# FFN activations interleaved per token in chunk pairs; the hidden scaling on VectorE out of PSUM, its rounding on GpSimd; four left taps by way of ScalarE and GpSimd

### What does this kernel compute?

```python
def act_quant(x):
    scale = 127.0 / jnp.clip(jnp.max(jnp.abs(x), axis=-1, keepdims=True), 1e-05)
    return jnp.clip(jnp.round(x * scale), -128, 127) / scale

h = bit_linear(x, w1)                                # (8, 512, 256) -> (8, 512, 1024)
h = depthwise_conv1d(h.transpose(0, 2, 1), conv_w, conv_b)   # 3 taps along the tokens
h = jax.nn.silu(h.transpose(0, 2, 1))
return bit_linear(h, w2)                             # act_quant over the 1024, ternary w2
```

### What does the change do?

The activations of a chunk pair are stored interleaved, so that both values of a token stand side by side in `hid`. VectorE's maximum walks over them token by token, pair by pair. VectorE multiplies by the scale straight out of PSUM (the copy `hscale` is gone), and GpSimd rounds to float16, which also undoes the interleaving. The left taps of chunks 1, 3, 5 and 6 go by way of ScalarE and GpSimd, where it was 1 and 2. The orders of TensorE's, ScalarE's and GpSimd's `feed` are changed to suit. `AX_XY` is the reduction over the last two axes.

```diff
...
@@ -23,7 +24,7 @@
 QH = P // L
 SC = H // QH
 VC = HC - 1
-SIDE = (1, 2)
+SIDE = (1, 3, 5, 6)
 EMB_SCALE = 0.15
 LN_EPS = 1e-5
 QMAX = 127.0
@@ -170,6 +171,10 @@
         w1_raw = hid[:, 0, SC:HC, :].rearrange("p c t -> p (c t)")
         w2_raw = hid[:, 1, SC:HC, :].rearrange("p c t -> p (c t)")
 
+        def pair(r, q):
+
+            return hid[:, r, 2 * q:2 * q + 2, :].rearrange("p c t -> p (c t)").rearrange("p (t k) -> p t k", k=2)
+
         hid_q = [y_norm[:, :, :, :].rearrange("p r t d -> p (r t d)").bitcast(F16).rearrange("p (c t) -> p c t", t=T),
                  sb("hid_q", [P, HC, T], F16)[:, :, :]]
         o_copy = sb("o_copy", [P, TT, D], F32)
...
@@ -439,7 +443,7 @@
             def spread_scale(b, r):
 
                 pe.wait_ge(s["hs_chain"], 3 * b + 2)
-                wait(pe, s["hs_ready"], b)
+                wait(pe, s["scaled"], 4 * b)
                 for t in range(TT):
                     mm = nc.tensor.matmul(bank[5][:, t * P:(t + 1) * P],
                                           ht[:, r, 3, t:t + 1].broadcast_to([P, P]), ident, start=True, stop=True)
@@ -477,6 +481,12 @@
                 for c in range(2, 6):
                     if live[2]:
                         expand(i + 2, c)
+                if rows_left:
+                    turn_x(B - 1, 0)
+                    turn_x(B - 1, 1)
+                else:
+                    contract(i, par, 0)
+                    contract(i, par, 1)
                 if live[1]:
                     turn_top(i + 1)
                 if live[2]:
@@ -486,22 +496,16 @@
                 if live[2]:
                     expand(i + 2, 7)
                 if rows_left:
-                    turn_x(B - 1, 0)
-                    turn_x(B - 1, 1)
-                else:
+                    pe.wait_ge(s["xt_ready"], 2 * B)
                     contract(i, par, 0)
                     contract(i, par, 1)
+                contract(i, par, 2)
+                contract(i, par, 3)
                 for c in range(2):
                     if live[3]:
                         expand(i + 3, c)
                 if live[2]:
                     convolve(i + 2)
-                if rows_left:
-                    pe.wait_ge(s["xt_ready"], 2 * B)
-                    contract(i, par, 0)
-                    contract(i, par, 1)
-                contract(i, par, 2)
-                contract(i, par, 3)
 
 
             for half in range(2):
@@ -676,9 +680,9 @@
             def left_tap(b, r, c):
 
                 act.wait_ge(s["p_psum"], HC * b + c + 1)
-                if c == SIDE[0]:
-                    wait(act, s["side_added"], len(SIDE) * b)
-                nc.scalar.activation(side[:, SIDE.index(c), 1:T], bank[c % 4][:, 0:T - 1], ACT.Copy,
+                n = SIDE.index(c)
+                wait(act, s["side_added"], len(SIDE) * (b - 1) + n + 1)
+                nc.scalar.activation(side[:, n, 1:T], bank[c % 4][:, 0:T - 1], ACT.Copy,
                                      scale=cws[:, c, 0:1]).then_inc(s["side_ready"], 1)
 
             def middle_tap(b, r, c):
@@ -715,18 +719,12 @@
                 wait(act, s["hid_rounded"], 4 * (b - 2) + q + 1)
                 k = 2 * (q % 2)
                 n = min(2, VC - 2 * q)
-                nc.scalar.activation(hid[:, r, 2 * q:2 * q + n, :].rearrange("p c t -> p (c t)"),
-                                     pre[:, k:k + n, :].rearrange("p c t -> p (c t)"), ACT.Silu).then_inc(s["silu_ready"], 1)
+                dst = pair(r, q).rearrange("p t k -> p k t")
+                nc.scalar.activation(dst[:, 0:n, :], pre[:, k:k + n, :], ACT.Silu).then_inc(s["silu_ready"], 1)
                 if n == 1:
                     act.wait_ge(s["conv_psum"], b + 1)
-                    nc.scalar.activation(hid[:, r, VC, :], bank[VC % 4][:, :], ACT.Silu,
+                    nc.scalar.activation(dst[:, 1, :], bank[VC % 4][:, :], ACT.Silu,
                                          bias=cb[:, VC:HC]).then_inc(s["silu_ready"], 1)
-
-            def put_scale(b):
-
-                act.wait_ge(s["hs_psum"], b + 1)
-                wait(act, s["scaled"], 4 * b)
-                nc.scalar.activation(hscale[:, :], bank[5][:, :], ACT.Copy).then_inc(s["hs_ready"], 1)
 
             def feed(i, par, rows_left=False):
                 live = stages(i)
@@ -734,23 +732,25 @@
                     silu(i + 1, 1 - par, 3)
                 if live[2]:
                     taps(i + 2, par, 1)
-                if live[-1]:
-                    for t in range(TT):
-                        put_o(i - 1, 1 - par, t)
-                if live[2]:
                     silu(i + 2, par, 0)
                     taps(i + 2, par, 2)
-                    silu(i + 2, par, 1)
-                if live[1]:
-                    put_scale(i + 1)
-                if live[2]:
-                    taps(i + 2, par, 3)
-                    silu(i + 2, par, 2)
-                if live[3]:
-                    taps(i + 3, 1 - par, 0)
                 if rows_left:
                     put_xt(B - 1, 0)
                     put_xt(B - 1, 1)
+                else:
+                    put_o(i, par, 0)
+                    put_o(i, par, 1)
+                if live[2]:
+                    silu(i + 2, par, 1)
+                    taps(i + 2, par, 3)
+                    silu(i + 2, par, 2)
+                if rows_left:
+                    put_o(i, par, 0)
+                    put_o(i, par, 1)
+                put_o(i, par, 2)
+                put_o(i, par, 3)
+                if live[3]:
+                    taps(i + 3, 1 - par, 0)
 
 
             exponent(B - 1, 1, 0)
...
@@ -886,12 +883,14 @@
                 nc.gpsimd.tensor_tensor(pre[:, c % 4, 1:T], pre[:, c % 4, 1:T], side[:, SIDE.index(c), 1:T],
                                         ALU.add).then_inc(s["side_added"], 1)
 
-            def scale_hidden(b, r, q):
-
-                pool.wait_ge(s["hs_ready"], b + 1)
-                v = hid[:, r, 2 * q:2 * q + 2, :]
-                nc.gpsimd.tensor_tensor(v, v, hscale[:, :].unsqueeze(1).broadcast_to([P, 2, T]),
-                                        ALU.mult).then_inc(s["scaled"], 1)
+            def round_hidden(b, r, q):
+
+                pool.wait_ge(s["scaled"], 4 * b + q + 1)
+                if q == 0:
+                    wait(pool, s["o_psum"], TT * (b - 1))
+                pool.sem_inc(s["round_gate"], 1)
+                nc.gpsimd.tensor_scalar(hid_q[r][:, 2 * q:2 * q + 2, :], pair(r, q).rearrange("p t k -> p k t"), ROUND, ROUND,
+                                        ALU.add, ALU.subtract).then_inc(s["hid_rounded"], 1)
 
             def finish(b):
 
@@ -903,49 +902,41 @@
             def feed(i, par, rows_left=False):
 
                 live = stages(i)
-                for c in SIDE[:1]:
-                    if live[2]:
-                        add_side(i + 2, par, c)
-                if live[0]:
-                    scale_hidden(i, par, 3)
-                for c in SIDE[1:]:
-                    if live[2]:
-                        add_side(i + 2, par, c)
-                if live[-1]:
-                    finish(i - 1)
                 if rows_left:
                     low_part(B - 1)
+                if live[2]:
+                    for c in SIDE[:3]:
+                        add_side(i + 2, par, c)
                 if live[1]:
-                    for q in range(3):
-                        scale_hidden(i + 1, 1 - par, q)
+                    for q in range(HC // 2):
+                        round_hidden(i + 1, 1 - par, q)
+                if live[2]:
+                    add_side(i + 2, par, SIDE[3])
+                finish(i)
 
             attend(B - 3, 1)
 
             quantise(B - 3)
             root(B - 2)
             low_part(B - 3)
-            for c in SIDE:
+            for c in SIDE[:3]:
                 add_side(0, 0, c)
-
             quantise(B - 2)
             root(B - 1)
-            add_side(1, 1, SIDE[0])
+            add_side(0, 0, SIDE[3])
             low_part(B - 2)
-            for c in SIDE[1:]:
+            for c in SIDE[:3]:
                 add_side(1, 1, c)
-            for q in range(3):
-                scale_hidden(0, 0, q)
+            for q in range(HC // 2):
+                round_hidden(0, 0, q)
+            add_side(1, 1, SIDE[3])
             quantise(B - 1)
             feed(0, 0, rows_left=True)
             with pool.Fori(1, B - 4, 2) as i:
                 for k in range(2):
                     feed(i + k, 1 - k)
             feed(B - 3, 1)
-            scale_hidden(B - 2, 0, 3)
-            finish(B - 3)
-            scale_hidden(B - 1, 1, 2)
-            scale_hidden(B - 1, 1, 3)
-            finish(B - 2)
+            feed(B - 2, 0)
 
 
         @block.vector
@@ -1156,8 +1147,8 @@
 
                 dve.wait_ge(s["silu_ready"], 5 * b + 5)
                 wait(dve, s["top_psum"], b)
-                V.tensor_reduce(top[:, :], hid[:, r, :, :].rearrange("p c t -> p t c"), AX_X, ALU.max,
```

(60 more changed lines are left out.)

### Where does the old version spend its time?

One profiled execution on the slowest core, in us unless ns is written; L12 is line 12 of the kernel. 1 busy time (PEld: TensorE's weight loads), 2 busy tenths in 40 slices (PEclk: granted clock), 3 DMA queues, 4 the chain that ended last, 5 costly groups with the idle time before them and its releaser, 6 DMA issues.

```text
span 381.6 us, 4638 instructions
## 1 busy us (share of the span) xinstructions
PE 278.7 (73%) x1419; PEld 177.7 (47%) x1429; DVE 315.5 (83%) x461; ACT 201.9 (53%) x320; POOL 210.5 (55%) x143
## 2 busy tenths in 40 slices
PE   3654898788696969969776738859696677956355
PEld 2410665557484847656534214535352444524243
DVE  5678749787879696865398899999999999999894
ACT  3415135455564646958885736645666474764020
POOL 2005044285849393844344948496394946949290
PEclk9999999698989988997896958989898998989586
DMA  7200000000000000000000000010010101001103
GB/s 264 113 0 1 2 0 0 0 3 0 3 0 0 0 0 1 2 0 0 3 0 0 1 2 0 0 55 3 0 55 0 55 0 55 2 2 52 56 2 110
DMA packets 5569, 8.01 MB, mean 21 GB/s; under 512 B 576, under 2 KB 4928, under 8 KB 5296
## 3 DMA queue, kind: packets, MB, share of 16 engines
q1 hardware_dynamic: 5552, 7.80, 5.7%
HBM read 3.60 MB, written 4.19 MB: 20 GB/s over the span
## 4 chain that ended last, share of the span: by engine, by line
DVE 48%; PE 31%; issue 11%; ACT 7%; DVEq 1%; DMA 1%; SPq 0%; POOL 0%; ACTq 0%; POOLq 0%
DVE top L1159 9%; PE bank L336 7%; DVE pre L1152 5%; DVE hid_q L1198 5%; DVE count L1025 5%; DVE pre L1145 4%; PE bank L313 4%; DVE onehot L1028 4%; PE bank L278 3%; PE bank L416 3%; PE bank L323 3%; DVE y_norm L1198 2%; PE bank L351 2%; ACT pre L689 1%; DVE onehot L1022 1%
## 5 line engine op out<-in xcount | busy, mean ns | idle before, releaser
L893 POOL TENSOR_TENSOR hid<-hid,hscale 128x1024 f32<-128x1024 f32 x30 | 77.4, 2600 | 13.6 <-ACT hscale L729 13.5
L416 PE MATMUL bank<-xs_t,w1t 128*128 128x512 f16 (+1 forms) x256 | 67.2, 410 | 4.7 <-DVE pre L1152 3.2
L836 POOL TENSOR_TENSOR hid<-hid,count 128x1024 f32<-128x1024 f32 x16 | 42.3, 2655 | 39.8 <-ACT hid L591 39.8
L1159 DVE TENSOR_REDUCE top<-hid 128x512 f32<-128x4096 f32 x8 | 57.7, 7215 | 2.4 <-ACT hid L722 2.4
L718 ACT ACTIVATE hid<-pre 128x1024 f32<-128x1024 f32 (+1 forms) x32 | 30.6, 957 | 37.8 <-DVE pre L1152 27.6
L886 POOL TENSOR_TENSOR pre<-pre,side 128x511 f32<-128x511 f32 x16 | 22.7, 1420 | 44.7 <-DVE pre L1152 44.7
L689 ACT ACTIVATE pre<-bank,cb,cws 128x512 f32<-128x512 f32 x56 | 41.8, 778 | 1.7 <-PE bank L416 0.9
L416 PEld LDWEIGHTS bank<-xs_t,w1t 128*128 128x128 f16 x256 | 25.7, 104 | 36.1 <-issue 8.5
L1152 DVE SCALAR_TENSOR_TENSOR pre<-bank,cws,pre 128x511 f32<-128x511 f32 x56 | 39.5, 740 | 0.6
L851 POOL TENSOR_SCALAR xq<-xr,st 128x256 f32<-128x256 f32 x32 | 15.4, 497 | 43.1 <-ACT xr L617 43.1
L313 PE MATMUL bank<-v_blk,hid 128*128 128x68 f32 x256 | 36.3, 303 | 3.6 <-DVE y_norm L1053 3.6
(11 more groups left out here) (137 smaller groups left out, 573.1 us busy)
## 6 DMA issues: line engine op xcount, KB each, us to landing
out<-h SPq DMA_DIRECT2D x7, 512.0 KB, 2.8
hid<-in_w SPq DMA_DIRECT2D x2, 1024.0 KB, 7.5
wa<-in_w_attn SPq DMA_DIRECT2D x1, 768.0 KB, 4.5
out<-h SPq DMA_DIRECT2D x2, 256.0 KB, 2.1
wp<-in_w_proj SPq DMA_DIRECT2D x1, 256.0 KB, 8.7
emb<-in_emb SPq DMA_DIRECT2D x1, 128.0 KB, 2.1
r<-in_ck SPq DMA_DIRECT2D x2, 64.0 KB, 2.0
ids<-in_x SPq DMA_DIRECT2D x1, 96.0 KB, 2.2
```

Of the source, the lines that this page charges most:

```text
L416: mm = nc.tensor.matmul(bank[c % 4][:, :], w1t[:, j, c * P:(c + 1) * P], xs_t[:, a * DC + j, bass.ds(b, 1), :].rearrange("p o t -> p (o t) ...
L836: nc.gpsimd.tensor_tensor(e, e, count[:, r:r + 1, :].broadcast_to([P, 2, T]), ALU.mult).then_inc(s["weighted"], 1)
L893: nc.gpsimd.tensor_tensor(v, v, hscale[:, :].unsqueeze(1).broadcast_to([P, 2, T]), ALU.mult).then_inc(s["scaled"], 1)
L1159: V.tensor_reduce(top[:, :], hid[:, r, :, :].rearrange("p c t -> p t c"), AX_X, ALU.max, apply_absolute_value=True).then_inc(s["top_ready" ...
```

### What were the times without the change?

| | |
|---|---|
| time, median of 3 runs | 385.91 us (385.54 to 389.67) |
| span of the profiled execution | 381.6 us |
| busy over the span: VectorE, TensorE, GpSimd, ScalarE | 315.5, 278.7, 210.5, 201.9 us |
| busy in 305 to 330 us: VectorE, TensorE, GpSimd, ScalarE | 24.82, 20.35, 16.59, 16.20 of 25 us |
| starts of the token-maximum reduction, L1159, in four steps of `feed` and the tail | 264.20, 285.45, 308.76, 329.98, 350.98 us |
| the roundings, L1198, in 255 to 330 us | 7 into `hid_q` and 8 into `y_norm`'s buffer, 16.1 us in all |
| one addition of a side tap on GpSimd, L886, same stretch | 1.49 us |

### What was expected?

VectorE was taken to bound the feed steps from 230 us on; seven steps gaining about 11 us, the tail about 6, less perhaps 2 in start-up, gave about 15 us saved: 371 us, range 361 to 382.

### What happened to the run time?

Change in run time: +13.2%.

The changed kernel took 436.35 us (436.21 to 437.95) against 385.73 us before (the median of four runs now), a ratio of 1.132 with a 95% interval of 1.125 to 1.140: 13% slower. Its profiled execution spans 434.6 us, 53.0 more than before.

The account below looks back on a forecast made before the run.

Parts of the forecast that it names:

- the price of GpSimd's rounding: In each feed step, GpSimd would round at about 1.05 us or somewhat more for each of four roundings.
- The strided read: In GpSimd's rounding, reading with a stride might make it cost somewhat more than 1.05 us; no exact size given.
- The chain: In a feed step, fourth rounding, chunk 6's left tap (about 1.5), two silus (1.3), ending 1.5 to 3 us after VectorE's taps.
- the way to slower: In feed, reduction stays 7.2 us and GpSimd's queue makes steps wait over 3 us: near 391 us; slower by over 1%, 0.09.
- the 2.9 us of the reduction: Per step on VectorE, the token maxima's reduction would fall from 7.24 to 4.3 us with pairs adjacent, saving 2.9.
- the price of the scaling out of PSUM: Per step on VectorE, four scalings of 1024 elements from PSUM would cost 1.2 us each, 4.8 in all.
- the reduction over adjacent pairs: On VectorE, the token maxima over 4096 values would run at 1.0 ns an element, 4.3 us.
- VectorE would lose work: In each feed step, VectorE would lose about 3.9 us net: taps and roundings leave, scalings come, the reduction shortens.
- the gain of the rest: Over the whole kernel, about 15 us gained, with the moved rounding priced at about 1.05 us or somewhat more.
- the tail: At the end, scaling 4.5 us and rounding 5.5 become an overlapped 6 or 7; with other savings, about 6 us gained.
- the sum: Whole kernel: seven steps gain about 11 us, the tail about 6, start-up costs perhaps 2; about 15 us gained.

### Why was the prediction wrong?

The forecast was 371 us (361 to 382), faster; the kernel took 436.35, 13% slower than before.

The main cause is the price of GpSimd's rounding. It takes 3.69 us for 1024 elements, where the prediction priced it at about 1.05 "or somewhat more". That step failed: the price was read from another instruction of the same engine, size and types, the conversion of L855, which multiplies twice by 1.0. The rounding adds and subtracts a constant, and in this kernel GpSimd takes 3.7 us for that form; the kernel before has no instruction of GpSimd with that pair, so its trace could not show the price. With the two operations exchanged for multiplications, and nothing else changed, the kernel took 355.54 us: 80.8 us less, as 32 roundings shorter by 2.55 us each would have it (81.6). The strided read, which the prediction did name as a doubt, costs 0.06 us a rounding (3.63 us when read contiguously, with 433.48 us for the kernel).

How the price got onto the path was foreseen, and only mis-sized. The prediction said that the fourth rounding is followed by the side tap of chunk 6, two silus and then the next sequence's maximum, and that this ends 1.5 to 3 us after VectorE runs out of work. The chain is there link by link, and VectorE waits 11.4 us for it: four roundings are 14.7 us where 4.2 were counted. The time that it named for the way to slower, 391 us, rested on a wait of over 3 us and on a reduction that stays at 7.2 us; the wait came, the slow reduction did not. Seven times the 2.9 us of the reduction on top of 371 already make 391, so a longer wait had no price in that figure.

With the side tap of chunk 6 out of GpSimd's queue and back on VectorE, the roundings left dear, the kernel took 401.71 us, 34.6 less than the changed kernel, yet still 4.3% more than before. In its trace the contraction waits for the fourth rounding, and the transposes of the maxima stand behind it on TensorE. So the loss is not just one order of one queue: with the first path gone, a second one through those roundings set the step.

What was right: the price of the scaling out of PSUM (forecast 1.2 us, measured 1.22), of the reduction over adjacent pairs (4.3 and 4.42), and that VectorE would lose work. VectorE's price alone, though, no longer set the step.

What was too small: the gain of the rest. With the operation at the price that the prediction had given it (contiguous, two multiplications, 1.046 us) the kernel took 353.73 us, 32.0 less than before, and its profiled execution 29.7 less, where about 15 were forecast. By the starts of the reductions of that run, 23.6 of the 29.7 us came in the seven steps (22.4 to 19.0 us each, forecast 1 to 2.4 a step), 8.9 in the tail (forecast 6), and 2.8 were lost before (forecast 2). In the seven steps VectorE's busy time fell by 29.8 us (151.5 to 121.8), 4.3 a step where 3.9 were forecast, and its idle time rose by 6.1 us, 0.9 a step where the forecast had 1.5 to 3: that wait is where most of the missed gain lies. Inside the 4.3, a small operation on the scale that had mostly stood at 2.11 us beside GpSimd's work fell to 0.20, while a like one rose from 0.17 to 0.7 or 0.8; that net 1.0 us a step was in no term of the sum. In the tail the forecast took 5.5 us for the four roundings, which is their time on the path to the end; its row shows 6.78 for them. The measured outcome is thus +81 us from the form of the rounding and -30 from all else, by the run with two multiplications and the strided read kept.

The Trainium skill, GPSIMD Engine Reference, section 3.1, gives about 1.03 cycles an element for up to two operations; the runs show two rates, 1.1 and 3.6 ns an element, by the pair of operations, and the measurement decides. Section 7 of the same page puts the cliff of strided reads above a step of 8 bytes; this read steps by 8, and its cost of 0.06 us in 3.69 (0.09 in 1.14 with two multiplications) agrees.

Left open: what makes the two prices. Eight pairs of operations were timed in the rounding's place; every pair with a subtraction took about 3.7 us, but so did two additions, so the subtraction alone is not the reason, and no run shows what is.

### What carries over to other kernels?

Before work is moved to GpSimd, price it from an instruction with the same two operations, not only the same size and types: here the form made 1.1 or 3.7 us of it. Then look at what stands behind the moved work in that engine's queue; a cheap instruction that another engine waits for, queued behind four dear ones, turned nearly their whole price into waiting here. That an engine looks half idle on the page (GpSimd before, 55%) says nothing on the latency of the work given to it.

### What was not expected of the hardware?

GpSimd's two-operation form with constants has two prices for 1024 float32 values to float16, read with a step of 8 bytes: 1.13 to 1.15 us for add then multiply, multiply then add and twice multiply (the last 1.05 contiguous), and 3.69 to 3.75 us for every form tried with a subtraction and for twice add (3.63 contiguous for add then subtract).

VectorE's reduction over 4096 values took 7.24 us with a step of 2 KB between values and 4.42 with pairs side by side, 1.77 and 1.08 ns a value. The Trainium skill, SBUF — State Buffer, in its note on cachelines (section Door 1: The DMA port swizzle), says that float32 reads cost more when each falls on a new line of 16 bytes and fewer than two fall on one; the two times agree with it.

Some small operations of VectorE in SBUF last until GpSimd's current instruction ends. In the timeline before, the 4-element multiplication on the scale (L1172) starts within an addition of GpSimd and ends with it, at 342.3; in six of the eight sequences it does so and takes 1.93 to 2.17 us, and in the other two, with GpSimd idle, 0.20 and 0.23. The reciprocal just before it, within the same addition, is not held up:

```profile
339.90 2.37 POOL L901 TENSOR_TENSOR h<-h,o_copy 128x1024 f32<-128x1024 f32 x1
...
340.03 0.18 DVE L1171 RECIPROCAL ht<-ht 128x4 f32<-128x4 f32 x1
340.13 2.17 DVE L1172 TENSOR_SCALAR ht<-ht,wscale 128x4 f32<-128x4 f32 x1
```

And after, the same with the operation before the reciprocal (L1168 before, L1159 now), which ends with the side tap at 322.9 and so takes 0.64 us in place of 0.17:

```profile
321.64 1.26 POOL L883 TENSOR_TENSOR pre<-pre,side 128x511 f32<-128x511 f32 x1 [4.49 <-DVE pre L1143]
322.29 0.64 DVE L1159 TENSOR_SCALAR ht<-ht 128x4 f32<-128x4 f32 x1
```
